# A macaron layer on one core: the order of loads, scales and token normalization ahead of the first product

## The chip, the cores and the metric

One core of a Trainium2 chip runs the whole program. The metric is device time in microseconds, the median of several executions.

## The reference, cut to what matters

```python
x = x + 0.5 * ffn(layernorm(x), w_gate, w_up, w_down)
x = x + attention(layernorm(x), w_qkv, w_out, q_gain)
x = x + 0.5 * ffn(layernorm(x), w_gate, w_up, w_down)

def ffn(x, w_gate, w_up, w_down):
    gate = einsum('bsd,hd->bsh', x, w_gate)
    up = einsum('bsd,hd->bsh', x, w_up)
    return einsum('bsh,dh->bsd', silu(gate) * up, w_down)
```

x is 8 batches of 512 tokens by 512, f32; w_gate and w_up are 2048 x 512, w_down is 512 x 2048. The layernorm has no weights.

## The kernel before

Every f32 matrix product is made of three f16 products: each operand is split into a high and a low f16 part. Ahead of the first product a prologue prepares w_gate and w_up in eight tiles of 512 rows. For each tile VectorE takes the maxima of the rows and makes of them a power of two in four operations on columns ("w scales"), ScalarE scales the rows ("w rows"), TensorE transposes the tile into four banks of PSUM ("w turn"; even tiles use banks 0 to 3, odd ones 4 to 7), and ScalarE copies the high part and VectorE subtracts for the low part ("w out"). The first two tiles of 128 tokens then go through "stats", "norm", "turn" (through bank 3) and "split", and the gate, up and down products of the first feed-forward begin, with the preparation of w_down laid between them. One list, made by order(), gives the stages; each engine goes through its own of them in that order and waits on semaphores.

Of the kernel before, what the change touches and what calls it, by code (L numbers as in the profile page):

```python
# [22 lines left out]
AX_X = mybir.AxisListType.X  # L23
RMAX = bass.bass_isa.ReduceOp.max
F32, F16, BF16, I32 = mybir.dt.float32, mybir.dt.float16, mybir.dt.bfloat16, mybir.dt.int32

P = 128
B, S, D, H = 8, 512, 512, 16
HD = D // H
HID = 2048  # L30
KC = D // P
TT = S // P
HC = HID // P
# [9 lines left out]
LEAST = 2.0 ** -60  # L43
MASKED = -1e36
EXP_BITS = 0x7F800000
# [3 lines left out]
def build(nc, x, w_qkv, w_out, q_gain, w_gate, w_up, w_down, rope, out):  # L49
    def sb(name, cols, dt):  # L50
        return nc.alloc_sbuf_tensor(name, [P, cols], dt)
# [5 lines left out]
    WQ = sb("WQ", 2 * KC * 3 * D, F16)[:, :].rearrange("p (s k n) -> p s k n", s=2, k=KC)  # L57
# [11 lines left out]
    def words(name, first=0, n=None):  # L69
        a, size = place[name]  # L70
        n = size - first if n is None else n
        assert first + n <= size
        return arena[:, a + first:a + first + n]

    def halves(name, first=0, n=None):
        return words(name, first, n).bitcast(F16)


    xa = words("xa").rearrange("p (t d) -> p t d", t=TT)
    xb = words("xb").rearrange("p (t d) -> p t d", t=TT)  # L80

    X = [xa, xb]
    xn = [words("xn"), words("qt", 0, D)]
    XT = [halves(n).rearrange("p (s k n) -> p s k n", s=2, k=KC) for n in ("xt", "xt2")]

    YT0, YT1 = (halves("yt", 0, 2 * S).rearrange("p (s k n) -> p s k n", s=2, k=2),
# [34 lines left out]
    RAW = [arena[:, 2048 * (i + 1):2048 * (i + 2)].rearrange("p (i d) -> p i d", i=4) for i in range(4)]  # L121
# [14 lines left out]
    ropev = ropet[:, :].rearrange("p (t c) -> p t c", t=TT)  # L136
    gain = sb("gain", 5 * H, F32)
    hscale = sb("hscale", H, F32)
    wmax = sb("wmax", 32, F32)
    wpow = sb("wpow", 32, F32)  # L140
    wrec = sb("wrec", 32, F32)
    wscale = sb("wscale", 32, F32)
    tscale = sb("tscale", HC, F32)
    pgu = sb("pgu", HC, F32)
# [31 lines left out]
    def wd_bank(m):  # L176
# [5 lines left out]
    PCOLS = (slice(0, 512), slice(512, SW))  # L182
    OUT_BANK = (2, 0, 1, 2)

    names = """c_in raw0 raw1 raw2 raw3 down_in qkv_in out_in c_made wscaled wsent w_tr w_hi w_lo
        dn_tr dn_st gmax_in gmax_all scales wd_hi wd_lo sel_done pro_hi pro_lo dve_pro pool_pro
        x_in0 x_in1 stored0 stored1 x1_done x2_done out_ready var_ready rstd_ready xn_done xt_ps xt_hi xt_lo
        qk_ps v_ps qs_done sq_done vhi_done vlo_done ssq_ready r_ready qn_done rope_done
# [45 lines left out]
    def order():  # L234
# [19 lines left out]
        def put(*stages):  # L254
            if goal["count"] is not None:
                return
            for stage in stages:
                seen[stage] = at[0]
                o.append(stage)
                held[0] = stage[0] == "values" or held[0] and stage[0] != "y out"  # L260
# [169 lines left out]
        for j in range(8):  # L430
            if j + 2 < 8:
                put(("w scales", j + 2))
            if j + 1 < 8:
                put(("w rows", j + 1))
            put(("w turn", j))
            if j == 7:
                put(("stats", 0, 0, 0), ("stats", 0, 0, 1), ("norm", 0, 0, 0), ("turn", 0, 0, 0), ("norm", 0, 0, 1))
            put(("w out", j))
        put(("split", 0, 0, 0), ("turn", 0, 0, 1), ("split", 0, 0, 1))
        normalize(24, 0, 0, (2, 3))  # L440
        late = {n + 1: [("wd turn", n), ("wd out", n)] + [("wd max", n // 4)] * (n % 4 == 3) for n in range(HC)}
        late[19] = [("wd scales", 0)]
        for k in range(HC):
            late[20 + k] = [("wd parts", k)]
# [39 lines left out]

    def xn_of(b, u, t):

        return t % 2 if (b, u) in ((0, 0), (B - 1, 2)) else 0

    def tile_no(b, hf, t):
# [27 lines left out]
    def run(stages):  # L517
        for stage in ORDER:
            if stage[0] in stages:
                stages[stage[0]](*stage[1:])  # L520

    with nc.Block() as block:

        @block.sync
        def _(sp):
            def half_of(batch, th):
                return batch[th * TH:(th + 1) * TH, :].rearrange("(t p) d -> p t d", p=P)


            sp.dma_start(ropev, rope.rearrange("(t p) c -> p t c", p=P)).then_inc(s["c_in"], 16)  # L530
            sp.dma_start(gain[:, 0:H], q_gain.rearrange("(a n) -> a n", a=1).broadcast_to([P, H])).then_inc(s["c_in"], 16)
            for j in range(8):
                w = (w_gate if j < 4 else w_up)[(j % 4) * 512:(j % 4 + 1) * 512, :]
                if j >= 4:
                    sp.wait_ge(s["w_tr"], j - 3)
                sp.dma_start(RAW[j % 4], w.rearrange("(i p) d -> p i d", p=P)).then_inc(s[f"raw{j % 4}"], 16)
                if j in (4, 5):
                    th = j - 4
                    sp.dma_start(xa[:, 2 * th:2 * th + 2, :], half_of(x[0], th)).then_inc(s[f"x_in{th}"], 16)
            for t in range(4):  # L540
                sp.dma_start(RAWD[t], w_down[t * P:(t + 1) * P, :]).then_inc(s["down_in"], 16)
            sp.dma_start(RAWQ, w_qkv.rearrange("(k p) n -> p k n", p=P)).then_inc(s["qkv_in"], 16)
# [127 lines left out]
        @block.scalar  # L670
        def _(act):
            def scale_rows(j):
                act.wait_ge(s["wsent"], j + 1)
                for i in range(4):
                    c, r = 4 * j + i, RAW[j % 4][:, i, :]
                    ins = nc.scalar.activation(r, r, ACT.Copy, scale=wscale[:, c:c + 1])
                ins.then_inc(s["wscaled"], 1)
# [119 lines left out]
        def _(dve):  # L797
            V_ = nc.vector
            n = [0]

            def link(ins):
                n[0] += 1
                ins.then_inc(s["dve_pro"], 1)
                dve.wait_ge(s["dve_pro"], n[0])

            def power_of_two(out, in_):

                link(V_.tensor_scalar(out, in_, LEAST, None, ALU.max))
                link(V_.tensor_scalar(out.bitcast(I32), out.bitcast(I32), EXP_BITS, None, ALU.bitwise_and))

            link(V_.memset(lnbias[:, :], 14 * LN2))

            dve.wait_ge(s["c_in"], 32)
            g0, g1, g2, g3, g4 = (gain[:, i * H:(i + 1) * H] for i in range(5))
            link(V_.tensor_scalar(g1.bitcast(I32), g0.bitcast(I32), 0x7FFFFFFF, None, ALU.bitwise_and))
            power_of_two(g2, g1)
            link(V_.reciprocal(g3, g2))
            link(V_.tensor_tensor(g4, g0, g3, ALU.mult))
            link(V_.tensor_scalar(hscale[:, :], g2, 2.0 ** -24, None, ALU.mult))


            def w_scales(j):
                c = slice(4 * j, 4 * j + 4)
                dve.wait_ge(s[f"raw{j % 4}"], 16 * (j // 4 + 1))
                link(V_.tensor_reduce(wmax[:, c], RAW[j % 4], AX_X, ALU.max, apply_absolute_value=True))
                power_of_two(wpow[:, c], wmax[:, c])
                link(V_.reciprocal(wrec[:, c], wpow[:, c]))
                V_.tensor_scalar(wscale[:, c], wrec[:, c], 2.0 ** 13, None, ALU.mult).then_inc(s["wsent"], 1)

            def w_out(j):  # L830
                W = WG if j < 4 else WU
                for k in range(KC):
                    dve.wait_ge(s["w_hi"], 4 * j + k + 1)
                    c = slice((j % 4) * 512, (j % 4 + 1) * 512)
                    V_.tensor_tensor(W[:, 1, k, c], ps((j % 2) * 4 + k), W[:, 0, k, c], ALU.subtract).then_inc(s["w_lo"], 1)
                if j == 7:
                    link(V_.tensor_scalar(tscale[:, :], wpow[:, 0:HC], 2.0 ** -23, None, ALU.mult))
                    link(V_.scalar_tensor_tensor(out=pgu[:, :], in0=wpow[:, 0:HC], scalar=2.0 ** 5, in1=wpow[:, HC:2 * HC], op0=ALU.mult, op1=ALU.mult))

            pro_link = link  # L840
            links = [0]
# [21 lines left out]
                chained(V_.bn_aggr(mv[:, 2 * t:2 * t + 2], stat[:, 6 * t:6 * t + 6]))  # L863
                V_.tensor_scalar(var2[:, t:t + 1], mv[:, 2 * t + 1:2 * t + 2], LN_EPS, 2.0 ** -18, ALU.add, ALU.mult).then_inc(s["var_ready"], 1)

            xn_reader = [None, None]

            def norm(b, u, t):
                k, i = place_of_norm[b, u, t], xn_of(b, u, t)
# [155 lines left out]
            def weights(out_, k):  # L1025
# [2 lines left out]
                V_.scalar_tensor_tensor(out=W[:, 1].rearrange("p k n -> p (k n)"), in0=raw, scalar=gscale[:, c:c + 1],  # L1028
                                        in1=W[:, 0].rearrange("p k n -> p (k n)"), op0=ALU.mult, op1=ALU.subtract).then_inc(s["pro_lo"], 1)

            run({"w scales": w_scales, "w out": w_out, "wd max": wd_max, "wd scales": wd_scales, "wd parts": wd_parts, "magnitude": magnitude, "scales": scales, "weights": weights,
                 "stats": stats, "norm": norm, "split": split, "gated": gated, "parts": parts, "residual": residual,
                 "qk out": qk_out, "v out": v_out, "unit": unit, "stack": stack, "stack out": stack_out, "row max": row_max,
                 "maxima": maxima, "max rows copy": max_rows, "exp low": exp_low, "y norm": y_norm, "y out": y_out, "y turn": y_turn, "out residual": out_residual})
# [2 lines left out]
        def _(pe):  # L1037
# [10 lines left out]
            def wait(name, k):  # L1048
                pe.wait_ge(s[name], k)

            reader = {2: None, 3: ("w_lo", 28)}
            scored = [None]

            def take(bank, *last):

                if reader[bank]:
                    wait(*reader[bank])
                reader[bank] = last
# [6 lines left out]
                    ins = T_.transpose(ps(bank, kc * P, P), xn[xn_of(b, u, t)][:, kc * P:(kc + 1) * P], ident[:, :])  # L1065
                ins.then_inc(s["xt_ps"], 1)

            def w_turn(j):
                pe.wait_ge(s["wscaled"], j + 1)
                if j >= 2:  # L1070
                    pe.wait_ge(s["w_lo"], 4 * (j - 1))
                for k in range(KC):
                    for i in range(4):
                        ins = T_.transpose(ps((j % 2) * 4 + k, i * P, P), RAW[j % 4][:, i, k * P:(k + 1) * P], ident[:, :])
                ins.then_inc(s["w_tr"], 1)

            def wd_turn(m):
                q, t = m // 4, m % 4
# [18 lines left out]
            def gate(j):  # L1097
                b, f, i = steps[j]
                if j >= 2:
                    pe.wait_ge(s["gated"], j - 1)  # L1100
                if i % HC == 0:
                    pe.wait_ge(s["xt_lo"], place_of_norm[b, 2 * f, 2 * (i // HC) + 1] + 1)
                half_product(j, WG, 0)
# [172 lines left out]
```

## Time and profile before

| what | value |
|---|---|
| time, median of 3 runs | 2815.13 us (2815.12 to 2816.86) |
| the profiled execution, time | 2815.85 us |
| the profiled execution, span | 2814.0 us |
| TensorE matmul busy in the span | 2749.1 us (98%) |
| VectorE busy | 1756.3 us (62%) |
| ScalarE busy | 1208.5 us (43%) |
| start of the first gate product | 60.30 us |

The profile is of one execution. Busy time is what an engine spends in its instructions; in the rows, an idle time in brackets is that of the engine ahead of the instruction, with what ended it. PE is TensorE's matmuls, DVE is VectorE, ACT is ScalarE.

### The profile page before, as it was taken

What the parts mean: (1) busy time and instruction counts of PE and PEld (TensorE: products, weight loads), DVE (VectorE), ACT (ScalarE), POOL (GpSimd) and SP (SyncE); (2) the same over time, 40 slices, a digit from 0 to 9 for tenths busy, and PEclk for the clock granted to TensorE, in tenths of its full rate; (3) what the DMA queues carried; (4) which work ended last, traced back from release to release, by engine and by line L of the source; (5) the groups of instructions that cost most, each with busy time, mean ns of one, the idle gap of its engine ahead of it and who ended that gap; (6) DMA issues with size and microseconds to landing.
All of it is one profiled execution on the core that took longest, in us unless ns stands there. A gap on an engine that the chain in (4) does not pass through costs nothing.

```text
span 2814.0 us, 56217 instructions
## 1 busy us (share of the span) xinstructions
PE 2749.1 (98%) x23232; PEld 2024.6 (72%) x23232; DVE 1756.3 (62%) x4158; ACT 1208.5 (43%) x2250; POOL 530.7 (19%) x820
## 2 busy tenths in 40 slices
PE   4999999999999999999999999999999999999999
PEld 4677777777777777777767777677777777777776
DVE  7766666666656566566656666566666757676643
ACT  5443444354434444343434445334443445354422
POOL 0012132213130302203121121211203131313100
PEclk8999999999999999999999999999999999999999
DMA  6000000000000000000000000000000000000000
GB/s 256 1 16 1 16 1 1 1 16 16 1 1 16 16 1 1 1 16 16 2 1 9 9 16 1 1 16 8 9 1 16 16 2 1 1 16 6 4 9 16
DMA packets 16574, 39.37 MB, mean 14 GB/s; under 512 B 1472, under 2 KB 1472, under 8 KB 15808
## 3 DMA queue, kind: packets, MB, share of 16 engines
q1 hardware_dynamic: 16320, 35.79, 3.6%
q8 instruction: 183, 3.00, 0.4%
q14 instruction: 71, 0.58, 0.1%
HBM read 26.35 MB, written 9.44 MB: 13 GB/s over the span
## 4 chain that ended last, share of the span: by engine, by line
PE 89%; DVE 8%; ACT 2%; issue 1%; DMA 0%; POOL 0%; SPq 0%; DVEq 0%; ACTq 0%
PE psum L1042 26%; PE psum L1044 26%; PE psum L1043 26%; PE psum L1173 2%; PE psum L1196 2%; PE psum L1208 2%; PE psum L1065 1%; PE psum L1155 1%; PE psum L1151 1%; PE psum L1174 1%; DVE mneg L936 1%; DVE arena L886 1%; DVE arena L884 1%; PE psum L1209 1%; DVE arena L957 1%
## 5 line engine op out<-in xcount | busy, mean ns | idle before, releaser
L1042 PE MATMUL psum<-arena,WG 128*128 128x256 f16 x2048 | 558.7, 273 | 4.9 <-DVE arena L886 3.5
L1044 PE MATMUL psum<-arena,WG 128*128 128x256 f16 x2048 | 558.7, 273 | 0.0
L1043 PE MATMUL psum<-arena,WG 128*128 128x256 f16 x2048 | 558.6, 273 | 0.0
L1042 PE MATMUL psum<-arena,WU 128*128 128x256 f16 x2048 | 558.4, 273 | 0.0
L1044 PE MATMUL psum<-arena,WU 128*128 128x256 f16 x2048 | 558.4, 273 | 0.0
L1043 PE MATMUL psum<-arena,WU 128*128 128x256 f16 x2048 | 558.3, 273 | 0.0
L884 DVE SCALAR_TENSOR_TENSOR arena<-arena,psum 128x256 f32<-128x256 f32 x512 | 214.9, 420 | 481.2 <-ACT arena L776 480.3
L776 ACT ACTIVATE arena<-psum,tscale 128x256 f32<-128x256 f32 x512 | 242.6, 474 | 588.0 <-PE psum L1044 587.4
L1042 PE MATMUL psum<-WD,arena 128*128 128x512 f16 x1024 | 388.2, 379 | 3.9 <-DVE arena L890 3.9
L1044 PE MATMUL psum<-WD,arena 128*128 128x512 f16 x1024 | 388.0, 379 | 0.0
L1043 PE MATMUL psum<-WD,arena 128*128 128x512 f16 x1024 | 387.9, 379 | 0.0
L649 POOL TENSOR_SCALAR_AFFINE_SELECT arena<-arena 128x128 f32<-128x128 f32 (+1 forms) x384 | 124.1, 337 | 1196.4 <-ACT arena L758 1196.0
L782 ACT ACTIVATE arena<-arena 128x256 f16<-128x256 f32 x512 | 212.9, 416 | 301.9 <-DVE arena L886 298.6
L890 DVE TENSOR_TENSOR arena<-arena 128x256 f16<-128x256 f32 x512 | 220.7, 431 | 115.7 <-ACT arena L782 113.4
L758 ACT ACTIVATE arena<-psum,lnbias,hscale 128x512 f32<-128x512 f32 (+1 forms) x256 | 222.7, 885 | 154.4 <-PE psum L1196 150.8
L624 POOL TENSOR_TENSOR rn<-ss,mhalf 128x16 f32<-128x16 f32 x64 | 192.8, 3013 | 271.0 <-DVE ss L904 270.7
L1042 PEld LDWEIGHTS psum<-arena,WG 128*128 128x128 f16 x2048 | 200.2, 98 | 56.2 <-DVE arena L886 4.7
L1043 PEld LDWEIGHTS psum<-arena,WG 128*128 128x128 f16 x2048 | 200.4, 98 | 49.2
L936 DVE TENSOR_REDUCE mneg<-psum 128x1 f32<-128x512 f32 (+3 forms) x512 | 224.1, 484 | 14.5 <-PE psum L1174 13.9
L886 DVE SCALAR_TENSOR_TENSOR arena<-arena,psum 128x256 f32<-128x256 f32 x512 | 215.3, 421 | 17.5
L1044 PEld LDWEIGHTS psum<-arena,WG 128*128 128x128 f16 x2048 | 200.3, 98 | 23.6
L1044 PEld LDWEIGHTS psum<-arena,WU 128*128 128x128 f16 x2048 | 200.2, 98 | 23.6
(147 smaller groups left out, 4531.3 us busy)
## 6 DMA issues: line engine op xcount, KB each, us to landing
arena<-in_L_attn_x SPq DMA_DIRECT2D x16, 512.0 KB, 3.7
out<-arena SPq DMA_DIRECT2D x16, 512.0 KB, 2.8
arena<-in_L_ffn_w_gate SPq DMA_DIRECT2D x4, 1024.0 KB, 9.4
arena<-in_L_ffn_w_up SPq DMA_DIRECT2D x4, 1024.0 KB, 6.5
WD<-in_L_ffn_w_down SPq DMA_DIRECT2D x4, 1024.0 KB, 10.7
arena<-in_L_attn_w_qkv SPq DMA_DIRECT2D x1, 3072.0 KB, 21.5
arena<-in_L_attn_w_out SPq DMA_DIRECT2D x1, 1024.0 KB, 5.4
park<-arena SPq DMA_DIRECT2D x2, 512.0 KB, 2.8
```

The lines of the kernel that those rows point to most:

```text
L624: nc.gpsimd.tensor_tensor(rn[:, c], ss2[:, c], mhalf[:, :], ALU.pow).then_inc(s["r_ready"], 1)
L649: return nc.gpsimd.affine_select(out=blocks, in_=blocks, compare_op=ALU.is_ge, fill=0.0, base=0, pattern=[[0, n], [1, P]], channel_multipl ...
L758: nc.scalar.activation(P32[:, c], ps(0, 0, SW)[:, c], ACT.Exp, bias=lnbias[:, 0:1], scale=hscale[:, c1:c1 + 1]).then_inc(s["exp_done"], 1)
L776: nc.scalar.activation(fH[j % 2], ps(4 + j % 2, 0, TH), ACT.Tanh, scale=tscale[:, c:c + 1]).then_inc(s["tanh_done"], 1)
L782: nc.scalar.activation(H2(j)[0], fH[j % 2], ACT.Copy).then_inc(s["h_hi"], 1)
L884: V_.scalar_tensor_tensor(out=fH[j % 2], in0=fH[j % 2], scalar=1.0, in1=g, op0=ALU.add, op1=ALU.mult).then_inc(s["a_done"], 1)
L886: V_.scalar_tensor_tensor(out=fH[j % 2], in0=fH[j % 2], scalar=2.0 ** -50, in1=u, op0=ALU.mult, op1=ALU.mult).then_inc(s["gated"], 1)
L890: V_.tensor_tensor(H2(j)[1], fH[j % 2], H2(j)[0], ALU.subtract).then_inc(s["h_lo"], 1)
L936: ins = V_.tensor_reduce(mnegv[:, t, h:h + 1], ps(0, QSEG[t], (t + 1) * P), AX_X, ALU.max, negate=True)
L1042: T_.matmul(o, lhs(0), rhs(0), start=first, stop=False)
L1043: T_.matmul(o, lhs(0), rhs(1), start=False, stop=False)
L1044: return T_.matmul(o, lhs(1), rhs(0), start=False, stop=last)
```

## The change

The first weight tile is loaded ahead of the rope table and the gains, in two halves with a semaphore each, and its maxima, scales and row scaling go by halves too. The factor 2^-13 is drawn into the first of the column operations, so that a tile has three and not four; the constants of tscale and pgu are changed to fit, and both are made right behind the scales of the last tile. The arithmetic on the gains goes behind the first products. The first half batch of x is loaded behind weight tile 3; the statistics of its two token tiles stand in tile 3, the normalizations in tile 4 (into two buffers that lie in WQ), the first transpose and split in tile 5, the second ahead of the fourth chunk of tile 6. The first products wait for the low parts of tile 7 that free their banks, and step 12 for all of them.

```diff
@@ -81,6 +81,7 @@
 
     X = [xa, xb]
     xn = [words("xn"), words("qt", 0, D)]
+    xn += [WQ.rearrange("p s k n -> p (s k n)").bitcast(F32)[:, i * D:(i + 1) * D] for i in range(2)]
     XT = [halves(n).rearrange("p (s k n) -> p s k n", s=2, k=KC) for n in ("xt", "xt2")]
 
     YT0, YT1 = (halves("yt", 0, 2 * S).rearrange("p (s k n) -> p s k n", s=2, k=2),
...
@@ -432,13 +432,20 @@
                 put(("w scales", j + 2))
             if j + 1 < 8:
                 put(("w rows", j + 1))
-            put(("w turn", j))
-            if j == 7:
-                put(("stats", 0, 0, 0), ("stats", 0, 0, 1), ("norm", 0, 0, 0), ("turn", 0, 0, 0), ("norm", 0, 0, 1))
+            if j == 6:
+                put(("w turn", 6, (0, 1, 2)), ("turn", 0, 0, 1), ("split", 0, 0, 1), ("w turn", 6, (3,)))
+            else:
+                put(("w turn", j, range(KC)))
+            if j == 3:
+                put(("stats", 0, 0, 0), ("stats", 0, 0, 1))
+            if j == 4:
+                put(("norm", 0, 0, 0), ("norm", 0, 0, 1))
+            if j == 5:
+                put(("turn", 0, 0, 0), ("split", 0, 0, 0))
             put(("w out", j))
-        put(("split", 0, 0, 0), ("turn", 0, 0, 1), ("split", 0, 0, 1))
         normalize(24, 0, 0, (2, 3))
         late = {n + 1: [("wd turn", n), ("wd out", n)] + [("wd max", n // 4)] * (n % 4 == 3) for n in range(HC)}
+        late[3].append(("gains",))
         late[19] = [("wd scales", 0)]
         for k in range(HC):
             late[20 + k] = [("wd parts", k)]
...
@@ -484,6 +491,8 @@
 
     def xn_of(b, u, t):
 
+        if (b, u) == (0, 0) and t < 2:
+            return 2 + t
         return t % 2 if (b, u) in ((0, 0), (B - 1, 2)) else 0
 
     def tile_no(b, hf, t):
...
@@ -527,16 +536,20 @@
                 return batch[th * TH:(th + 1) * TH, :].rearrange("(t p) d -> p t d", p=P)
 
 
-            sp.dma_start(ropev, rope.rearrange("(t p) c -> p t c", p=P)).then_inc(s["c_in"], 16)
-            sp.dma_start(gain[:, 0:H], q_gain.rearrange("(a n) -> a n", a=1).broadcast_to([P, H])).then_inc(s["c_in"], 16)
             for j in range(8):
-                w = (w_gate if j < 4 else w_up)[(j % 4) * 512:(j % 4 + 1) * 512, :]
+                w = (w_gate if j < 4 else w_up)[(j % 4) * 512:(j % 4 + 1) * 512, :].rearrange("(i p) d -> p i d", p=P)
                 if j >= 4:
                     sp.wait_ge(s["w_tr"], j - 3)
-                sp.dma_start(RAW[j % 4], w.rearrange("(i p) d -> p i d", p=P)).then_inc(s[f"raw{j % 4}"], 16)
-                if j in (4, 5):
-                    th = j - 4
-                    sp.dma_start(xa[:, 2 * th:2 * th + 2, :], half_of(x[0], th)).then_inc(s[f"x_in{th}"], 16)
+                if j == 0:
+                    for i in (0, 2):
+                        sp.dma_start(RAW[0][:, i:i + 2, :], w[:, i:i + 2, :]).then_inc(s["raw0" if i == 0 else "half0"], 16)
+                else:
+                    sp.dma_start(RAW[j % 4], w).then_inc(s[f"raw{j % 4}"], 16)
+                if j == 3:
+                    for th in range(2):
+                        sp.dma_start(xa[:, 2 * th:2 * th + 2, :], half_of(x[0], th)).then_inc(s[f"x_in{th}"], 16)
+                    sp.dma_start(ropev, rope.rearrange("(t p) c -> p t c", p=P)).then_inc(s["c_in"], 16)
+                    sp.dma_start(gain[:, 0:H], q_gain.rearrange("(a n) -> a n", a=1).broadcast_to([P, H])).then_inc(s["c_in"], 16)
             for t in range(4):
                 sp.dma_start(RAWD[t], w_down[t * P:(t + 1) * P, :]).then_inc(s["down_in"], 16)
             sp.dma_start(RAWQ, w_qkv.rearrange("(k p) n -> p k n", p=P)).then_inc(s["qkv_in"], 16)
...
@@ -670,8 +683,10 @@
         @block.scalar
         def _(act):
             def scale_rows(j):
-                act.wait_ge(s["wsent"], j + 1)
+                act.wait_ge(s["wsent"], j + 2 if j else 1)
                 for i in range(4):
+                    if j == 0 and i == 2:
+                        act.wait_ge(s["wsent"], 2)
                     c, r = 4 * j + i, RAW[j % 4][:, i, :]
                     ins = nc.scalar.activation(r, r, ACT.Copy, scale=wscale[:, c:c + 1])
                 ins.then_inc(s["wscaled"], 1)
...
@@ -810,22 +825,21 @@
 
             link(V_.memset(lnbias[:, :], 14 * LN2))
 
-            dve.wait_ge(s["c_in"], 32)
-            g0, g1, g2, g3, g4 = (gain[:, i * H:(i + 1) * H] for i in range(5))
-            link(V_.tensor_scalar(g1.bitcast(I32), g0.bitcast(I32), 0x7FFFFFFF, None, ALU.bitwise_and))
-            power_of_two(g2, g1)
-            link(V_.reciprocal(g3, g2))
-            link(V_.tensor_tensor(g4, g0, g3, ALU.mult))
-            link(V_.tensor_scalar(hscale[:, :], g2, 2.0 ** -24, None, ALU.mult))
-
-
             def w_scales(j):
-                c = slice(4 * j, 4 * j + 4)
-                dve.wait_ge(s[f"raw{j % 4}"], 16 * (j // 4 + 1))
-                link(V_.tensor_reduce(wmax[:, c], RAW[j % 4], AX_X, ALU.max, apply_absolute_value=True))
-                power_of_two(wpow[:, c], wmax[:, c])
-                link(V_.reciprocal(wrec[:, c], wpow[:, c]))
-                V_.tensor_scalar(wscale[:, c], wrec[:, c], 2.0 ** 13, None, ALU.mult).then_inc(s["wsent"], 1)
+                for i in range(0, 4, 2 if j == 0 else 4):
+                    if j:
+                        c, rows = slice(4 * j, 4 * j + 4), RAW[j % 4]
+                        dve.wait_ge(s[f"raw{j % 4}"], 16 * (j // 4 + 1))
+                    else:
+                        c, rows = slice(i, i + 2), RAW[0][:, i:i + 2, :]
+                        dve.wait_ge(s["half0" if i else "raw0"], 16)
+                    link(V_.tensor_reduce(wmax[:, c], rows, AX_X, ALU.max, apply_absolute_value=True))
+                    link(V_.tensor_scalar(wpow[:, c], wmax[:, c], LEAST, 2.0 ** -13, ALU.max, ALU.mult))
+                    link(V_.tensor_scalar(wpow[:, c].bitcast(I32), wpow[:, c].bitcast(I32), EXP_BITS, None, ALU.bitwise_and))
+                    V_.reciprocal(wscale[:, c], wpow[:, c]).then_inc(s["wsent"], 1)
+                if j == 7:
+                    link(V_.tensor_scalar(tscale[:, :], wpow[:, 0:HC], 2.0 ** -10, None, ALU.mult))
+                    link(V_.scalar_tensor_tensor(out=pgu[:, :], in0=wpow[:, 0:HC], scalar=2.0 ** 31, in1=wpow[:, HC:2 * HC], op0=ALU.mult, op1=ALU.mult))
 
             def w_out(j):
                 W = WG if j < 4 else WU
...
@@ -833,9 +847,15 @@
                     dve.wait_ge(s["w_hi"], 4 * j + k + 1)
                     c = slice((j % 4) * 512, (j % 4 + 1) * 512)
                     V_.tensor_tensor(W[:, 1, k, c], ps((j % 2) * 4 + k), W[:, 0, k, c], ALU.subtract).then_inc(s["w_lo"], 1)
-                if j == 7:
-                    link(V_.tensor_scalar(tscale[:, :], wpow[:, 0:HC], 2.0 ** -23, None, ALU.mult))
-                    link(V_.scalar_tensor_tensor(out=pgu[:, :], in0=wpow[:, 0:HC], scalar=2.0 ** 5, in1=wpow[:, HC:2 * HC], op0=ALU.mult, op1=ALU.mult))
+
+            def gains(*_):
+                dve.wait_ge(s["c_in"], 32)
+                g0, g1, g2, g3, g4 = (gain[:, i * H:(i + 1) * H] for i in range(5))
+                link(V_.tensor_scalar(g1.bitcast(I32), g0.bitcast(I32), 0x7FFFFFFF, None, ALU.bitwise_and))
+                power_of_two(g2, g1)
+                link(V_.reciprocal(g3, g2))
+                link(V_.tensor_tensor(g4, g0, g3, ALU.mult))
+                link(V_.tensor_scalar(hscale[:, :], g2, 2.0 ** -24, None, ALU.mult))
 
             pro_link = link
             links = [0]
...
@@ -1048,7 +1068,7 @@
             def wait(name, k):
                 pe.wait_ge(s[name], k)
 
-            reader = {2: None, 3: ("w_lo", 28)}
+            reader = {2: None, 3: ("w_lo", 20)}
             scored = [None]
 
             def take(bank, *last):
...
@@ -1065,14 +1085,17 @@
                     ins = T_.transpose(ps(bank, kc * P, P), xn[xn_of(b, u, t)][:, kc * P:(kc + 1) * P], ident[:, :])
                 ins.then_inc(s["xt_ps"], 1)
 
-            def w_turn(j):
+            def w_turn(j, chunks):
                 pe.wait_ge(s["wscaled"], j + 1)
                 if j >= 2:
                     pe.wait_ge(s["w_lo"], 4 * (j - 1))
-                for k in range(KC):
+                for k in chunks:
+                    if (j, k) == (6, 3):
+                        take(3, "w_lo", 28)
                     for i in range(4):
                         ins = T_.transpose(ps((j % 2) * 4 + k, i * P, P), RAW[j % 4][:, i, k * P:(k + 1) * P], ident[:, :])
-                ins.then_inc(s["w_tr"], 1)
+                if KC - 1 in chunks:
+                    ins.then_inc(s["w_tr"], 1)
 
             def wd_turn(m):
                 q, t = m // 4, m % 4
...
@@ -1098,6 +1121,8 @@
                 b, f, i = steps[j]
                 if j >= 2:
                     pe.wait_ge(s["gated"], j - 1)
+                if j in (0, 1, 12):
+                    pe.wait_ge(s["w_lo"], 29 + j if j < 2 else 32)
                 if i % HC == 0:
                     pe.wait_ge(s["xt_lo"], place_of_norm[b, 2 * f, 2 * (i // HC) + 1] + 1)
                 half_product(j, WG, 0)
```

## Rows read from the trace of the kernel before

**Rows 1.** The chain that ended last, 0 to 80 us: start, us, engine and line.

```profile
1.82 6.01 DMA arena<-in_L_ffn_w_gate
...
10.88 0.18 DVE wscale L828
...
18.07 2.48 DVE WG L835 x4
```

**Rows 2.** Groups of instructions, 0 to 110 us: busy us, mean ns | idle before.

```profile
L828 DVE TENSOR_SCALAR wscale<-wrec 128x4 f32<-128x4 f32 x8 | 1.4, 170 | 0.3
```

**Rows 3.** Timeline, 34 to 74 us: start, us, engine, line, operation, [idle before <-releaser].

```profile
48.30 2.48 DVE L835 TENSOR_TENSOR WU<-psum,WU 128x512 f16<-128x512 f32 x4 [0.73 <-ACT WU L683]
...
53.70 0.55 DVE L874 TENSOR_SCALAR arena<-arena,mv,rstd 128x512 f32<-128x512 f32 x1 [0.45 <-POOL rstd L619]
...
59.56 0.69 DVE L879 TENSOR_TENSOR arena<-psum,arena 128x512 f16<-128x512 f32 x1 [1.90 <-ACT arena L719]
...
60.30 0.39 PE L1042 MATMUL psum<-arena,WG 128*128 128x256 f16 x1 [1.42 <-DVE arena L879]
```

More of the change, by code:

```diff
@@ L140, in build @@
     wpow = sb("wpow", 32, F32)
-    wrec = sb("wrec", 32, F32)
     wscale = sb("wscale", 32, F32)
@@ L183, in build @@
     OUT_BANK = (2, 0, 1, 2)
-    names = """c_in raw0 raw1 raw2 raw3 down_in qkv_in out_in c_made wscaled wsent w_tr w_hi w_lo
+    names = """c_in raw0 half0 raw1 raw2 raw3 down_in qkv_in out_in c_made wscaled wsent w_tr w_hi w_lo
         dn_tr dn_st gmax_in gmax_all scales wd_hi wd_lo sel_done pro_hi pro_lo dve_pro pool_pro
@@ L864, in stats @@
                 V_.tensor_scalar(var2[:, t:t + 1], mv[:, 2 * t + 1:2 * t + 2], LN_EPS, 2.0 ** -18, ALU.add, ALU.mult).then_inc(s["var_ready"], 1)
-            xn_reader = [None, None]
+            xn_reader = [None] * 4
             def norm(b, u, t):
@@ L1029, in weights @@
                                         in1=W[:, 0].rearrange("p k n -> p (k n)"), op0=ALU.mult, op1=ALU.subtract).then_inc(s["pro_lo"], 1)
-            run({"w scales": w_scales, "w out": w_out, "wd max": wd_max, "wd scales": wd_scales, "wd parts": wd_parts, "magnitude": magnitude, "scales": scales, "weights": weights,
+            run({"gains": gains, "w scales": w_scales, "w out": w_out, "wd max": wd_max, "wd scales": wd_scales, "wd parts": wd_parts, "magnitude": magnitude, "scales": scales, "weights": weights,
                  "stats": stats, "norm": norm, "split": split, "gated": gated, "parts": parts, "residual": residual,
```

## The prediction

> The change acts only on the prologue, before the first matmul of the first product at 60.30 us; everything behind it is bound by TensorE, so what the prologue gives back should reach the end unchanged. In the prologue VectorE is the bound: from its first subtraction at 18.07 us to the last tile it hardly idles.
>
> Start. The first 1 MB load is issued at 1.82 us and lands 6.01 us later; VectorE's first scales are ready at about 11.1 [rows 1]. Issued first, the load goes out about a microsecond earlier, and its first half lets the maximum, scaling and transposes start while the second half travels. The gain arithmetic was only filler ahead of that load; behind the first products it falls into VectorE's waits. Tile 1 must still land, so of some 3.5 us won for the transposes I carry 2.9 us to the first subtraction.
>
> Column operations. One operation of 170 ns, with its gap 0.2 us, goes from each tile [rows 2]; five tiles lie on the chain behind 18.07: 1.0 us.
>
> Tokens. Statistics, normalization and both splits still cost VectorE the same, but not at the end: the waits of 0.73 and 1.90 us before subtraction and split, and a 0.45 us wait for the reciprocal root, go [rows 3], 3.1 us. The first product needs only the first of the last tile's four subtractions: 1.8 us more. Against that, the second split now comes behind ScalarE's last row scaling, and the fourth chunk of tile 6 must wait for bank 3 behind that split: about 2.7 us of new waits. Net 2.2 us.
>
> Sum: 2.9 + 1.0 + 2.2 = 6.1 us, so 2809.0 us.
>
> The strongest way to a slower kernel is the bank 3 interlock eating the token term while the first products run some 16 us longer at the low clock, which doubles the spacing of their matmuls: that would lose 8 us and end near 2817 us.
>
> I predict 2809.0 us, between 2806.6 and 2811.5 us. Chances: faster by over 0.2% 0.57, within 0.2% 0.41, slower 0.02; the forecast gain lies close to the 0.2% line.

## The result and the profile after

The changed kernel takes 2809.19 us (median of 17 runs, 2808.30 to 2810.44) against 2815.19 us before (median of 17, 2814.34 to 2816.86): 6.00 us less. The ratio is 0.9979, with a 95% interval of 0.9971 to 0.9986, so it is faster, by about 0.2%.

| | before | after |
|---|---|---|
| time of the profiled execution, us | 2815.85 | 2809.82 |
| its span, us | 2814.0 | 2807.4 |
| VectorE's first subtraction, us | 18.07 | 15.29 |
| first gate product, us | 60.30 | 54.28 |
| first tanh (first gate and up product done), us | 66.78 | 59.06 |
| from the first tanh to the end of the span, us | 2747.2 | 2748.3 |

Everything that was won was won before the first tanh; what follows is as long as before, and in this profile 1.1 us longer.

The chain that ended last, of the kernel after, 0 to 60 us (start, us, engine and line):

```profile
1.78 7.47 DMA arena<-in_L_ffn_w_gate
...
12.00 0.19 DVE wscale L839
...
15.29 2.48 DVE WG L849 x4
...
47.74 0.70 DVE arena L899
...
48.58 4.30 PE psum L1096 x20
...
52.90 0.61 ACT WU L698
...
53.53 2.49 DVE WU L849 x4
```

Set beside [rows 1]: the chain still begins with a load, but with that of weight tile 1. Tile 0's scales are no longer on it. The first subtraction stands 2.78 us earlier. Near the end of the prologue the chain leaves VectorE for 20 transposes of weights on TensorE (4.30 us), which the chain of the kernel before did not have there.

VectorE's timeline of the kernel after, 0 to 12 us, shows the start (start, us, engine, line, operation, idle before and what ended it):

```profile
4.84 1.22 DVE L836 TENSOR_REDUCE wmax<-arena 128x2 f32<-128x1024 f32 x1 [3.93 <-DMA arena<-in_L_ffn_w_gate]
...
6.62 1.20 DVE L836 TENSOR_REDUCE wmax<-arena 128x2 f32<-128x1024 f32 x1
...
9.28 2.29 DVE L836 TENSOR_REDUCE wmax<-arena 128x4 f32<-128x2048 f32 x1 [0.85 <-DMA arena<-in_L_ffn_w_gate]
```

The first half is there at 4.84 us, both halves are reduced by 7.8 us, and then VectorE waits 0.85 us for tile 1. From 9.28 us on the load of tile 1 sets the pace, not the work on tile 0.

The column operations after, in the groups of 0 to 110 us (busy us, mean ns | idle before):

```profile
L839 DVE RECIPROCAL wscale<-wpow 128x4 f32<-128x4 f32 (+1 forms) x9 | 1.6, 175 | 0.3
L837 DVE TENSOR_SCALAR wpow<-wmax 128x4 f32<-128x4 f32 (+1 forms) x9 | 1.6, 173 | 0.3
L838 DVE TENSOR_SCALAR wpow<-wpow 128x4 int32<-128x4 int32 (+1 forms) x9 | 1.5, 170 | 0.3
```

Three groups, and the reciprocal writes wscale itself: the group of [rows 2] is gone, and each of the others is as long as it was. There are nine of each and not eight because tile 0 goes by halves.

The timeline of the kernel after, 40 to 60 us, around the second split and the first gate product:

```profile
47.09 0.62 ACT L734 ACTIVATE arena<-psum 128x512 f16<-128x512 f32 x1
47.74 0.69 DVE L899 TENSOR_TENSOR arena<-psum,arena 128x512 f16<-128x512 f32 x1
...
48.58 4.28 PE L1096 MATMUL psum<-ident,arena 128*128 128x128 f32 x20 [2.11 <-DVE arena L899]
49.70 2.06 ACT L698 ACTIVATE WU<-psum 128x512 f16<-128x512 f32 x4 [1.99 <-PE psum L1096]
50.33 2.48 DVE L849 TENSOR_TENSOR WU<-psum,WU 128x512 f16<-128x512 f32 x4 [1.90 <-ACT WU L698]
...
53.53 2.48 DVE L849 TENSOR_TENSOR WU<-psum,WU 128x512 f16<-128x512 f32 x4 [0.71 <-ACT WU L698]
...
54.28 0.28 PE L1062 MATMUL psum<-arena,WG 128*128 128x256 f16 x1 [1.42 <-DVE WU L849]
```

The waits of [rows 3] (0.73, 0.45 and 1.90 us) are gone, and two new ones stand here, 1.90 and 0.71 us. They follow one another like this: TensorE waits for the split (the fourth chunk of tile 6 needs bank 3), transposes 20 blocks without a gap, ScalarE copies only when the tile is complete, and VectorE waits for ScalarE. The first gate product is released by the first subtraction of the last tile, 0.75 us after that began.

That product shows one more thing. It is 0.28 us long, where the one of [rows 3] was 0.39 us. The stretches of the kernel before (length, then busy us and instructions of TensorE's matmuls, its weight loads, VectorE, ScalarE and GpSimd, then the clock granted to TensorE as a share of 2.4 GHz, the DMA share and GB/s):

```profile
55.00:60.00 5.00, 1.09 (x4) 0.72 (x4) 3.03 (x7) 0.60 (x1) 0.00 (x0) 0.50 0.21 83
60.00:65.00 5.00, 4.70 (x23) 3.51 (x24) 0.25 (x1) 0.60 (x1) 0.00 (x0) 0.50 0.00 0
```

and of the kernel after:

```profile
50.00:52.00 2.00, 2.00 (x11) 2.00 (x10) 1.67 (x3) 1.77 (x4) 0.00 (x0) 0.50 0.00 0
52.00:53.00 1.00, 0.86 (x6) 0.62 (x4) 0.82 (x2) 0.10 (x1) 0.00 (x0) 0.74 0.00 0
53.00:54.00 1.00, 0.00 (x0) 0.00 (x0) 0.47 (x1) 1.00 (x3) 0.00 (x0) 1.00 0.22 12
...
55.00:60.00 5.00, 4.60 (x42) 4.03 (x41) 1.44 (x3) 1.56 (x3) 0.00 (x0) 1.00 0.51 191
...
145.00:150.00 5.00, 5.00 (x31) 3.82 (x30) 4.22 (x8) 2.94 (x5) 2.06 (x1) 0.69 0.00 0
```

Before, TensorE did 1.09 us of work in the 5 us ahead of its products, and the first 5 us of products ran at 0.50, the level of 1.2 GHz. After, its dense transposes end 1.42 us ahead of the first product, and the clock is at 2.4 GHz when that begins. From the first gate product to the first tanh it takes 4.78 us after and 6.48 us before: 1.70 us more won. In this profile 1.1 us of that is lost again between 140 and 160 us, where the clock falls for a while (0.69 in 145 to 150 us), which it did not do in the same work before.

### The profile page after: what moved, and what is told of

It reads as the page before. It is cut to its first block, busy times and chain, and to the rows that moved or that the text cites. A ratio compares the mean times of both kernels' runs of the same rounds, so it can differ in the third digit from the quotient of the medians.

```text
span 2807.4 us, 56215 instructions
## 1 busy us (share of the span) xinstructions
PE 2750.5 (98%) x23232; PEld 2026.5 (72%) x23232; DVE 1755.9 (63%) x4154; ACT 1205.8 (43%) x2250; POOL 531.6 (19%) x820
## 4 chain that ended last, share of the span: by engine, by line
PE 89%; DVE 7%; ACT 2%; issue 1%; DMA 0%; SPq 0%; DVEq 0%; POOL 0%; ACTq 0%
PE psum L1062 26%; PE psum L1064 25%; PE psum L1063 25%; PE psum L1198 2%; PE psum L1221 2%; PE psum L1233 2%; PE psum L1085 1%; PE psum L1180 1%; PE psum L1176 1%; PE psum L1199 1%; DVE mneg L956 1%; DVE arena L906 1%; DVE arena L904 1%; PE psum L1234 1%; DVE arena L977 1%
```

## The experiments

Each kernel was timed against the kernel before on the same chip. The numbers of all, the times being medians and the rest from one profile each:

| kernel | time us | less than the kernel before beside it, us | first gate product | first tanh | tanh to the end |
|---|---|---|---|---|---|
| before | 2815.19 | | 60.30 | 66.78 | 2747.2 |
| after | 2809.19 | 6.00 | 54.28 | 59.06 | 2748.3 |
| after, old start | 2811.19 | 4.29 | 56.89 | 61.68 | 2746.9 |
| after, tokens at the end | 2811.35 | 4.13 | 55.97 | 62.60 | 2746.9 |
| after, product waits for the whole last tile | 2810.94 | 4.54 | 56.65 | 62.51 | 2747.0 |
| after, four column operations | 2810.14 | 5.34 | 55.86 | 60.65 | 2747.0 |
| after, bank 3 off the path | 2807.22 | 8.06 | 51.94 | 57.33 | 2747.1 |
| before, new start alone | 2812.81 | 2.47 | 57.62 | 63.17 | 2747.1 |

The kernel before took 2815.19 us beside the kernel after, 2815.48 us beside the next four and 2815.28 us beside the last two. So a difference between the kernel after and another one is uncertain by about 0.3 us for this reason alone.

But for the kernel after with its low clock near 145 us, the last column agrees within 0.3 us: behind the first tanh all of them take the same.

### The old start

```diff
+            sp.dma_start(ropev, ...)
+            sp.dma_start(gain[:, 0:H], ...)
             for j in range(8):
...
-                if j == 0:
-                    for i in (0, 2):
-                        sp.dma_start(RAW[0][:, i:i + 2, :], w[:, i:i + 2, :])...
+                sp.dma_start(RAW[j % 4], w).then_inc(s[f"raw{j % 4}"], 16)
```

> The changed kernel with the order of loads at the start undone: rope table and gains are loaded first again, weight tile 0 comes as one load and its maxima, scales and row scaling go undivided; the gain arithmetic stays behind the first products. If the start is worth what the two traces show up to VectorE's first subtraction (18.07 against 15.29 us), that subtraction goes back to about 18.1 us, the first gate product starts 2.8 us later, near 57.1 us, and the time is near 2812.0 us. Rival: the start is swallowed by later waits (VectorE's 1.90 and 0.71 us behind the second split); then the first gate product stays within 1 us of 54.3 us and the time within 1 us of 2809.2 us.

Measured: 2811.19 us (10 runs, 2810.33 to 2812.11), 2.00 us more than the kernel after. The first subtraction and the first gate product, in the timeline:

```profile
17.80 2.48 DVE L839 TENSOR_TENSOR WG<-psum,WG 128x512 f16<-128x512 f32 x4 [1.46 <-ACT WG L692]
...
56.89 0.28 PE L1052 MATMUL psum<-arena,WG 128*128 128x256 f16 x1 [1.42 <-DVE WU L839]
```

The first subtraction goes back by 2.51 us and the first gate product by 2.61 us, so nothing behind it swallows the start; the rival falls. The time goes back by less, 2.00 us, where 2.8 us were expected. The profile has no low clock near 145 us, where the one of the kernel after lost 1.1 us.

### The tokens at the end

```diff
-            if j == 6:
-                put(("w turn", 6, (0, 1, 2)), ("turn", 0, 0, 1), ("split", 0, 0, 1), ("w turn", 6, (3,)))
...
+            if j == 7:
+                put(("stats", 0, 0, 0), ("stats", 0, 0, 1), ("norm", 0, 0, 0), ("turn", 0, 0, 0), ("norm", 0, 0, 1))
             put(("w out", j))
+        put(("split", 0, 0, 0), ("turn", 0, 0, 1), ("split", 0, 0, 1))
```

> The changed kernel with the token tiles back at the end: statistics, norms, transposes and splits stand behind the last weight tile's transposes as in the kernel before; loads, halves and three column operations stay. If moving the tokens is worth 2.2 us net, the first gate product starts near 56.5 us and the time is near 2811.4 us. Rival: the move only trades old waits of VectorE (3.1 us) for new ones (2.6 us) and frees nothing; then the first gate product starts at 54.8 us or earlier and the time is 2809.7 us or less.

Measured: 2811.35 us (10 runs, 2810.32 to 2811.93), 2.16 us more. The timeline and a stretch of windows:

```profile
55.13 0.69 DVE L893 TENSOR_TENSOR arena<-psum,arena 128x512 f16<-128x512 f32 x1 [1.90 <-ACT arena L728]
55.97 0.37 PE L1056 MATMUL psum<-arena,WG 128*128 128x256 f16 x1 [1.50 <-DVE arena L893]
```

```profile
55.00:60.00 5.00, 4.03 (x20) 3.07 (x21) 0.69 (x1) 0.52 (x2) 0.00 (x0) 0.50 0.00 0
```

The time is as forecast, but not by the way forecast. The first gate product is only 1.69 us later, 0.5 us less than the theory said; the products then run at the low clock, and the first tanh is 3.54 us later. So in this trace the place of the tokens bore on the clock too.

### The product that waits for the whole last tile

```diff
-                    pe.wait_ge(s["w_lo"], 29 + j if j < 2 else 32)
+                    pe.wait_ge(s["w_lo"], 32)
```

> The changed kernel, but steps 0 and 1 wait for all four subtractions of the last weight tile, not only for the one that frees their bank. If the early start is most of the token term, the first gate product goes from 54.28 to about 56.1 us, and the first transpose of w_down behind it from 56.16 to about 57.5 us, 1.3 us later, so a time near 2810.5 us. Rival: interleaving the tokens itself carries the term and the early start gives nothing, since the transpose of w_down waits for the fourth subtraction anyway; then that transpose stays within 0.3 us of 56.2 us and the time near 2809.2 us.

Measured: 2810.94 us (10 runs, 2810.09 to 2812.51), 1.75 us more. The timeline:

```profile
54.10 2.48 DVE L849 TENSOR_TENSOR WU<-psum,WU 128x512 f16<-128x512 f32 x4 [0.93 <-ACT WU L698]
56.65 0.28 PE L1062 MATMUL psum<-arena,WG 128*128 128x256 f16 x1 [3.21 <-DVE WU L849]
...
57.12 0.42 PE L1063 MATMUL psum<-arena,WG 128*128 128x256 f16 x1
...
58.82 1.06 PE L1108 MATMUL psum<-ident,WD 128*128 128x128 f32 x4
```

The first theory holds: the early start carries most of what moving the tokens brings. Of the 2.37 us by which the first product is later, 0.57 us came from above the edit, in work that is the same as in the kernel after: VectorE's last subtractions begin at 54.10 instead of 53.53 us, behind transposes that ran at a lower clock in this execution; 1.80 us are left for the edit. The transpose of w_down comes 2.66 us later, more than expected: behind the wait of 3.21 us the first products still take 0.28 us, but from 57.12 us on they take 0.42 us, so the clock fell again. Against the tokens at the end this kernel is 0.41 us faster by its median, and the ranges of the two overlap: moving the tokens without the early start has no effect that these runs can tell from none.

### Four column operations

```diff
-                    link(V_.tensor_scalar(wpow[:, c], wmax[:, c], LEAST, 2.0 ** -13, ALU.max, ALU.mult))
+                    link(V_.tensor_scalar(wpow[:, c], wmax[:, c], LEAST, None, ALU.max))
...
-                    V_.reciprocal(wscale[:, c], wpow[:, c]).then_inc(s["wsent"], 1)
+                    link(V_.reciprocal(wrec[:, c], wpow[:, c]))
+                    V_.tensor_scalar(wscale[:, c], wrec[:, c], 2.0 ** 13, None, ALU.mult).then_inc(s["wsent"], 1)
```

> The changed kernel with four column operations for each weight tile again (the factor 2^13 in an operation of its own). If VectorE is the bound of the whole stretch, each of five tiles costs 0.2 us and the first gate product starts 1.0 to 1.2 us later, near 55.3 us, with a time near 2810.3 us. Rival: the last tiles are bound by TensorE's transposes behind the second split, and VectorE has slack there; then the first gate product starts under 0.9 us later, and the time is under 2810.1 us.

Measured: 2810.14 us (10 runs, 2809.10 to 2810.60), 0.95 us more. In VectorE's timeline the subtractions of tile 4 begin here:

```profile
39.87 2.48 DVE L851 TENSOR_TENSOR WU<-psum,WU 128x512 f16<-128x512 f32 x4
...
45.68 0.69 DVE L901 TENSOR_TENSOR arena<-psum,arena 128x512 f16<-128x512 f32 x1
```

The second line is the first token tile's split, behind the column operations of the last tile. The same two in the kernel after:

```profile
38.95 2.48 DVE L849 TENSOR_TENSOR WU<-psum,WU 128x512 f16<-128x512 f32 x4
...
44.55 0.69 DVE L899 TENSOR_TENSOR arena<-psum,arena 128x512 f16<-128x512 f32 x1
```

So 0.92 us have been lost by tile 4 and 1.13 us by the first split, for five operations. The first gate product is 1.58 us later in the profile; the other 0.45 us come from longer waits of VectorE ahead of the second split and of the last subtractions, with TensorE's clock at 0.50 throughout 40 to 50 us (0.61 in the kernel after). The rival, which gave VectorE slack, falls by the first gate product (1.58 us, where it allowed 0.9 us); the time, 0.04 us above the rival's bound, does not tell the two apart.

### Bank 3 off the path

Three chunks of tile 6 are signalled on their own, tile 7 is transposed next, and the fourth chunk of tile 6 is last on TensorE, ScalarE and VectorE.

```diff
-                put(("w turn", 6, (0, 1, 2)), ("turn", 0, 0, 1), ("split", 0, 0, 1), ("w turn", 6, (3,)))
+                put(("w turn", 6, (0, 1, 2)), ("turn", 0, 0, 1), ("split", 0, 0, 1), ("w out", 6, (0, 1, 2)))
+                continue
...
+            if j == 7:
+                put(("w turn", 6, (3,)), ("w out", 7, range(KC)), ("w out", 6, (3,)))
```

> The changed kernel without the bank 3 interlock on the path: the first three chunks of weight tile 6 have a semaphore of their own and are copied and subtracted at once, tile 7 is transposed next, and the fourth chunk of tile 6, which waits for bank 3, comes last. If that interlock (VectorE's waits of 1.90 and 0.71 us behind the second split) is what eats the gain of the interleaved tokens, the first gate product starts near 52.7 us, 1.6 us earlier, the first transpose of w_down near 55.2 us, 1.0 us earlier, and the time is near 2808.2 us. Rival: the transposes of the last two tiles at the low clock bound the stretch whatever the order; then the first gate product starts at 53.9 us or later and the time stays within 0.5 us of 2809.2 us.

Measured: 2807.22 us (7 runs, 2806.24 to 2808.35), 1.97 us less than the kernel after; against the kernel before 0.9971 (0.9959 to 0.9982). The timeline:

```profile
47.90 0.69 DVE L906 TENSOR_TENSOR arena<-psum,arena 128x512 f16<-128x512 f32 x1 [0.28 <-ACT arena L741]
48.51 1.88 DVE L856 TENSOR_TENSOR WU<-psum,WU 128x512 f16<-128x512 f32 x3
51.19 3.08 DVE L856 TENSOR_TENSOR WU<-psum,WU 128x512 f16<-128x512 f32 x5 [0.81 <-ACT WU L705]
51.94 0.36 PE L1069 MATMUL psum<-arena,WG 128*128 128x256 f16 x1 [0.56 <-DVE WU L856]
```

The wait of 1.90 us is gone and the first gate product comes 2.34 us earlier. The interlock did eat about 2 us; that the transposes alone bound the stretch falls. The edit gives the three chunks a signal of their own and also puts the fourth one last, and which of the two gives how much was not tried apart.

### The new start alone

The start's edits of the change, with the gain arithmetic behind the first products, in the kernel before:

```diff
+                if j == 0:
+                    for i in (0, 2):
+                        sp.dma_start(RAW[0][:, i:i + 2, :], w[:, i:i + 2, :]).then_inc(s["raw0" if i == 0 else "half0"], 16)
+                else:
+                    sp.dma_start(RAW[j % 4], w).then_inc(s[f"raw{j % 4}"], 16)
...
+        late[3].append(("gains",))
```

> The kernel before with the start of the changed kernel alone: weight tile 0 first and in halves, rope table and gains behind weight tile 3, gain arithmetic behind the first products; four column operations, and the tokens at the end. If the start adds to the rest, the first subtraction stands near 15.4 us, the first gate product near 57.6 us instead of 60.30 us, and the time is near 2812.6 us. Rival: without the other parts, the start's gain is lost again before the first products (in waits for the loads of the later tiles or at the tokens); then the first gate product starts at 59 us or later and the time is 2814 us or more.

Measured: 2812.81 us (10 runs, 2812.08 to 2815.71), 2.47 us under the kernel before on the same chip (2815.28 us); the ratio is 0.9991 (0.9982 to 1.0). That interval touches 1, so the start's worth is shown by the timeline more than by the time:

```profile
15.39 2.48 DVE L849 TENSOR_TENSOR WG<-psum,WG 128x512 f16<-128x512 f32 x4
...
57.62 0.39 PE L1056 MATMUL psum<-arena,WG 128*128 128x256 f16 x1 [1.42 <-DVE arena L893]
```

The first subtraction is 2.68 us earlier and the first gate product exactly as much. The start stands by itself, and the wait of the first gate product is that of the kernel before. The first tanh is 3.61 us earlier: the first products begin at the low clock here too, but it rises sooner, and from the product to the tanh it takes 5.55 instead of 6.48 us.

## Why the prediction was right, and where it was not

The prediction said 2809.0 us, between 2806.6 and 2811.5 us; measured were 2809.19 us.

**The main cause.** The change shortens the prologue: the first gate product starts at 54.28 us instead of 60.30 us, 6.02 us earlier, and the kernel is 6.00 us shorter. Undoing one part at a time cost 2.00 us for the start (loads in the old order and undivided), 2.16 us for the tokens (back at the end) and 0.95 us for the fourth column operation, 5.1 us of the 6.0 us together; with each taken against the kernel before that ran beside it, 1.71, 1.87 and 0.66 us, 4.2 us together. At the first gate product the three cost 2.61, 1.69 and 1.58 us, 5.88 us of the 6.02 us.

**That VectorE bounds the prologue and TensorE the rest** held, the first of the two up to the second token tile's split. Putting back one operation of about 0.2 us for each tile moved VectorE's work on tile 4 by 0.92 us and the first split by 1.13 us. Behind the second split VectorE waits 2.61 us in the kernel after, for work of TensorE. And from the first tanh to the end, seven of eight kernels took 2746.9 to 2747.2 us.

**The start, foretold as 2.9 us,** was 2.78 us at VectorE's first subtraction (18.07 to 15.29 us). That tile 1's load would hold back part of the gain was right: VectorE waits 0.85 us for it. With the start alone put into the kernel before, the first gate product came 2.68 us earlier and the kernel took 2812.81 us, 2.47 us less than the kernel before beside it. The gain arithmetic, moved behind the first products, indeed fell into a wait: it runs from 60.36 to 61.65 us in the timeline of VectorE, and the next maximum still waits 0.58 us for ScalarE behind it:

```profile
61.48 0.17 DVE L858 TENSOR_SCALAR hscale<-gain 128x16 f32<-128x16 f32 x1
61.69 0.42 DVE L910 TENSOR_TENSOR arena<-arena 128x256 f16<-128x256 f32 x1
62.69 2.29 DVE L1010 TENSOR_REDUCE dmax<-WQ 128x4 f32<-128x2048 f32 x1 [0.58 <-ACT WQ L706]
```

**The column operations, foretold as 1.0 us,** moved VectorE by 1.13 us up to the first token tile's split, about as foretold, and the first gate product by 1.58 us, where longer waits in a trace with a lower clock came on top. In time they were worth 0.95 us, or 0.66 us against the kernel before beside them.

**The tokens, foretold as 2.2 us net,** cost 2.16 us when they were put back at the end, but the step was wrong in its reasons in two places.

First, it set 3.1 us of old waits against 2.7 us of new ones, a gain of 0.4 us, and added 1.8 us for a product that needs only the first of the last tile's four subtractions. The sizes came out so: new waits of 1.90 and 0.71 us came; with the first products waiting for the whole last tile the kernel took 2810.94 us, 1.75 us more; and that kernel and the one with the tokens at the end are 0.41 us apart, with ranges that overlap. But the step blamed ScalarE's last row scaling in part, and that cost 0.10 us at most: VectorE is free at 47.64 us, ScalarE's copy for the second split is done at 47.71 us, and the split begins at 47.74 us. (In three of the other kernels VectorE did wait for this copy, 0.28 to 0.57 us.) What cost was bank 3, through which the second token tile is transposed, and the one signal for a whole weight tile: the fourth chunk of tile 6 waits for the split, and ScalarE and VectorE wait with the three chunks that are ready. With those three signalled on their own, tile 7 transposed next and the fourth chunk last, the kernel took 2807.22 us, 1.97 us less.

Second, TensorE's clock stood in the prediction only as a danger. In the traces it was a gain. In the kernel before, the first 5 us of products ran at a granted clock of 0.50; in the kernel after at 1.00, and from the first gate product to the first tanh it took 4.78 instead of 6.48 us, 1.70 us on top of the 6.02 us. It did not all stay: in the profile of the kernel after the clock is low again near 145 us and 1.1 us goes. With the tokens at the end the low clock came back (0.50 in 55 to 60 us, 6.63 us from the product to the tanh), so part of the 2.16 us is clock: the first product alone was 1.69 us later. The danger that was named, 16 us of first products at the low clock, was seen in no run; the longest such stretch lasted 5 us, with the tokens at the end. Its price was also added up wrongly: 2817 us is the forecast and 8 us, without the 2.2 us of the token term that it gives up as well, which would make 2819 us.

That the sum of the terms and the total met so closely is thus partly chance. At the first product the three terms were 2.9, 1.0 and 2.2 us by the forecast and 2.61, 1.58 and 1.69 us when each was put back, and these errors cancel; and a gain and a loss by the clock, which no term held, came out near each other.

**What stays open.** That the clock falls near 145 us was seen in one execution of the kernel after; how often it does so in the others is not known, and with it stays open why undoing the start costs 2.61 us at the first product and only 2.00 us in time. The work alone does not bring it about: in the kernel with four column operations TensorE comes to the same place 1.58 us later, behind the same wait of 2.39 us, and its clock stays at 1.00. How much of the 1.75 us for the early product is clock also stays open, as that kernel's first products ran partly at the low clock.

## What to carry to other kernels

Cutting waits on the bound engine is half of a reordering; the other half is whether what now stands between the last preparation and the first product is signalled in pieces as fine as its consumers can use: one chunk held back by a shared bank held back three that were ready, and freeing them was worth 2.0 us of the 8.1 us that the kernel with that signal gained. Where a small load arrives ahead of the first work, load first what the bound engine needs first, and look at once for the load that it then waits for. Look too at TensorE's clock in the first products of a dense phase: its level there was worth 1.7 us between two of these traces, and it can add to an effect or hide one.

## What the runs showed of the hardware

TensorE's clock is not a function of the kernel alone. In the kernel after and in the one whose first products wait for the whole last tile, all instructions up to that product are the same, and yet the granted clock was 0.61 in 40 to 50 us in one and 0.50 in the other, and the same 12 transposes of tile 6 took 2.54 and 2.77 us. The Trainium skill, page "TensorE: Matmul & The Clock Gate", Part 1, says so too: the moment at which the clock rises varies between runs of one kernel. The traces agree, with 0.57 us at VectorE's last subtractions here.

Transposes alone can bring the clock up. In the kernel before, where TensorE does nothing but f32 transposes up to 60.30 us, 16 of them took 3.68 us and the next 16 took 1.97 us:

```profile
37.03 3.68 PE L1074 MATMUL psum<-ident,arena 128*128 128x128 f32 x16 [1.73 <-ACT arena L676]
...
42.44 1.97 PE L1074 MATMUL psum<-ident,arena 128*128 128x128 f32 x16 [1.73 <-ACT arena L676]
```

In the kernel after TensorE had done nothing but such transposes from 48.58 to 52.86 us, and its clock was 0.74 in 52 to 53 us and 1.00 from 53 us on, before the first product. The same page, Part 4, states that the full clock does not engage for transposes in TensorE's transpose mode; these transposes of f32 blocks show otherwise, and the measurement decides.

Dense transposes ahead of the products do not assure the full clock, though. With the three chunks signalled on their own, TensorE transposed 20 blocks in 3.61 us and then waited 0.56 us; the granted clock was 0.50 from 49 to 52 us, and the first product took 0.36 us instead of 0.28 us.
